# Attention's stores of query and key parts begun by GpSimd, SyncE's loads of the stacks a later step of their own

## Chip, cores and metric

One core of one Trainium2 chip runs the kernel. The metric is the device time of one execution in microseconds (us). Lower is better.

## The reference

A layer of three residual steps on `x` of 16 batches x 256 tokens x 128 channels, in float32:

```python
x = x + 0.5 * ffn(layernorm(x))
x = x + attention(layernorm(x))
x = x + 0.5 * ffn(layernorm(x))
```

The feed-forward part quantises its activations and weights in blocks of 16 to a grid of eight magnitudes with a scale per block, and is `silu(gate) * up` with 352 inner channels, then a projection back. The attention part has 16 heads of 8 channels, is causal, and is computed with a softmax over 256 keys:

```python
Q, K, V = X @ Wq, X @ Wk, X @ Wv      # split into 16 heads of 8
A = softmax(where(causal, Q K^T / sqrt(8), -inf))
Y = (A V) @ Wo + bo
```

## The kernel before, in words

Five engines have an instruction stream each, and semaphores order them. There are three phases: the first feed-forward part, attention, the second feed-forward part, each a software pipeline over the 16 batches. A phase is a list of named steps (`ATT_ORDER` for attention), and each step has a lag (`ATT_LAG`): in turn `it` of the pipeline a step works on batch `it - lag`. Every engine walks the same list and does what it has under each name. Turns 0 to 7 of attention are written out, 8 to 15 are a loop of two rounds with four turns each, the rest is written out again. Where phases overlap, the order of a turn is a text of its own, which mixes steps of both phases (`f.` marks feed-forward steps): `WARM` for attention's turns 0 to 3, `FIRST_SCORES` for turn 4. These texts hold for TensorE, VectorE, ScalarE and GpSimd; SyncE takes `ATT_ORDER` in plain turns throughout.

Queries and keys must be exact to more than bfloat16. So a batch's queries and keys (128 channels x 512 columns) are split into three bfloat16 parts, in `qk_parts`, which has two buffers that alternate by batch (`PART_TURNS`):

- step `c1`, ScalarE, line 789: the first part. It waits until the stores of the batch two before it have landed, as that is the buffer's last reader.
- step `split`, VectorE, line 1088: the rest; step `c2`, ScalarE, line 793: the second part.
- step `third`, GpSimd, line 647: the third part. In the warm-up it also waits for a step of the feed-forward quantisation.

Step `stack`, SyncE, lines 504 to 523, sends the parts to HBM (three stores a batch, line 511, in pieces of 512 B) and reads them back in another arrangement, as stacks of rows on the partitions, one tile of each of `q_stack` and `k_stack` for four batches in turn (two loads, line 519, of 576 KB each; line 521 clears two rows). It waits for the third part, for the loads of the batch before, for its own stores, and for the last transposed scores of the batch whose tile it takes.

Scores are computed twice. Steps `S0` to `S11` (TensorE line 1325, VectorE line 1098) give each row's maximum; `S0` waits for the batch's loads. Steps `nm0` and `nm1` put the negated maxima of eight heads each into two rows of `q_stack`: TensorE transposes them (line 1338), ScalarE copies them out (line 809), SyncE loads them into the stack (line 532, 8 KB). Steps `ST0` to `ST11` (TensorE line 1361, ScalarE's exponential, line 821) then compute the transposed scores with the maxima subtracted; `ST0` waits for `nm0`'s load, `ST6` for `nm1`'s. Scores to values, projection and residual follow. GpSimd besides has the attention norm's small steps (`lnE`, lines 566 to 575), `bias` (line 652), and in the feed-forward parts the rescaling of quantised values (`f.xr`, `f.hr`, line 580).

Of the kernel before, what the change touches and what calls it, by code (L numbers as in the profile page):

```python
# [15 lines left out]
T = 256  # L16
# [10 lines left out]
PARTS = 3  # L27
# [54 lines left out]
ATT_LAG = {step: lag for lag, steps in enumerate((  # L82
    "lnS lnA lnE",
    "lnN bias xT xTc qk c1 split c2",
    "third stack",
    "v",
    "S0 S1 S2 S3 S4 S5 S6 S7 S8 S9 S10 S11 ns0 nm0",
    "ns1 nm1 ST0 ST1 ST2 ST3 ST4",
# [1 line left out]
    "oT0 oT1 n0 n1 yT yTc wo wa sS sA sE",  # L90
)) for step in steps.split()}
ATT_ORDER = """
ST5 ns1 S0 ST6 AV0 oT0 nm1 n0 ST7 third lnS S1 S2
ST8 v oT1 n1 lnN ST9 lnA S3 S4 AV1 ST10 S5 yT yTc xT S6
ST11 ns0 oc0 xTc S7 ST0 wo bias S8 ST1 AV2 stack wa nm0 sS S9
ST2 S10 sA lnE ST3 qk sE c1 ST4 split AV3 oc1 c2 S11
""".split()
ATT_UNROLL = 4
PART_TURNS = 2
# [10 lines left out]
NM_BUSY = {0: 8, 1: 5}  # L110
FFN_TURN = " ".join(f"f.{step}" for step in FFN_ORDER)
WARM = """
f.hT0 f.xT lnN f.hT1 f.xq f.gu0 v xT xTc f.lnV f.gu1 qk c1 third f.hq f.h0 f.h1 lnS lnA split lnE f.xr f.lnS f.dn0 f.hr f.lnN f.dn1 c2 stack
"""
FIRST_SCORES = """
third f.hT0 f.xT lnN f.hT1 f.xq f.gu0 v xT xTc f.gu1 qk c1 f.dn0 f.dn1 f.hq f.h0 f.h1 split f.hr f.xr c2 stack
"""
FIRST_REST = "f.hT0 f.hT1 f.dn0 f.dn1 f.hq f.hr"
REST_TRANSPOSES = "f.hT0 f.hT1 f.dn0 f.dn1"
# [69 lines left out]
def first(b, n):  # L189

    return isinstance(b, int) and b < n
# [30 lines left out]
def wait_apart(eng, semaphore, n, passed):  # L222


    eng.wait_ge(semaphore, n)
    if not isinstance(n, int):
        eng.sem_inc(passed, 1)
# [34 lines left out]
def all_phases(eng, ffn1, att, ffn2, last, done=0):  # L262


    ffn1.peeled(range(done, ffn1.start))
    ffn1.loop(eng)
    weave(ffn1, att, FFN_TO_ATT)
    att.loop(eng)
    weave(ffn2, att, ATT_TO_FFN)
    ffn2.loop(eng)  # L270
    ffn2.peeled(range(ffn2.end, ffn2.stop - 1))
    for name in LAST_ORDER:
        if name in last:
            last[name]()
# [20 lines left out]
def macaron_kernel(nc, X, Wq, Wk, Wv, Wo, bo, Wg, Wu, Wd, out):  # L295
# [6 lines left out]
    N_STORED = 3  # L302
# [7 lines left out]
    with ctx:  # L310
        def sb(name, shape, dt=F32, home=ctx):
            return home.enter_context(nc.sbuf_tensor(name, shape, dt))

        def sem(name):
            return ctx.enter_context(nc.semaphore(name))
# [89 lines left out]
        q_dram = nc.dram_tensor("q_parts", (ATT_UNROLL, PARTS, D, H, T), BF16, kind="Internal").ap()  # L405
        k_dram = nc.dram_tensor("k_parts", (ATT_UNROLL, 2 * PARTS - 1, D, H, T), BF16, kind="Internal").ap()
# [11 lines left out]
        class FfnBanks:  # L418
# [28 lines left out]
        taken = {k: sem(f"{k}_taken") for k in series}  # L447
        parts1_ready, parts2_ready, parts3_ready = (
            sem("parts1_ready"), sem("parts2_ready"), sem("parts3_ready"))
        parts_stored, stacks_loaded, bias_added = sem("parts_stored"), sem("stacks_loaded"), sem("bias_added")  # L450
        nm_step, inv_ready = sem("nm_step"), sem("inv_ready")
        nm_loaded = [sem(f"nm{n}_loaded") for n in range(HALVES)]
        stored = sem("stored")
# [13 lines left out]
        passed_sp, passed_pool, passed_dve, passed_pe = sem("passed_sp"), sem("passed_pool"), sem("passed_dve"), sem("passed_pe")  # L467
# [5 lines left out]
        def _(sp):  # L473
# [25 lines left out]
            for stack, rows, ready, steps in ((q_stack, mask_q, mask_q_ready, MASK_RUN + 1), (k_stack, mask_k, mask_k_ready, MASK_RUN + 2)):  # L499
                sp.wait_ge(ready, steps)  # L500
                sp.dma_start(stack[SROWS:ROWS, :, :, :].rearrange("p s h t -> p (s h) t"),
                             rows[:, :, :].rearrange("r j t -> r (j t)").unsqueeze(1).to_broadcast([MASK_ROWS, ATT_UNROLL * H, T])).then_inc(masks_stacked, 16)

            def stack(b, s, it):


                wait_apart(sp, parts3_ready, b + 1, passed_sp)
                if not first(b, 1):
                    wait_apart(sp, stacks_loaded, 16 * N_LOADED * b, passed_sp)
                for parts, first_part, n, lo in ((q_dram, 0, PARTS, 0), (k_dram, 0, PARTS, T), (k_dram, PARTS, PARTS - 1, T)):  # L510
                    sp.dma_start(parts[s, first_part:first_part + n].rearrange("i d h t -> (d h) i t"),  # L511
                                 qk_parts[:, s % PART_TURNS, 0:n, lo:lo + T]).then_inc(parts_stored, 16)
                wait_apart(sp, parts_stored, 16 * N_STORED * (b + 1), passed_sp)
                if not first(b, ATT_UNROLL):
                    wait_apart(sp, filled["ST"], CHUNKS * (b - ATT_UNROLL + 1), passed_sp)
                part = D * H * T
                for stack, parts, apart in ((q_stack, q_dram[s], 0), (k_stack, k_dram[s], part)):
                    turns = bass.AP(parts.tensor, parts.offset, [[H * T, PARTS * D], [apart, PARTS], [1, H * T]])
                    sp.dma_start(stack[0:QROWS, s], turns).then_inc(stacks_loaded, 16)  # L519
                width = HG * P  # L520
                sp.dma_start(q_stack[QROWS:SROWS, s].rearrange("p h t -> p (h t)").rearrange("p (n w) -> p n w", w=width),
                             zeros_bf[0:NM_PARTS].rearrange("p h k -> p (h k)").unsqueeze(1)
                             .to_broadcast([NM_PARTS, H * T // width, width])).then_inc(stacks_loaded, 16)
# [26 lines left out]
        def _(pool):  # L550
# [12 lines left out]
            def inverse_std(ln, n):  # L563

                pool.wait_ge(ln.step, LNSTEPS * (n + 1))
                nc.gpsimd.tensor_tensor(ln.mean_neg[:, :], ln.mv[:, :, 0], minus_one[:, :], ALU.mult).then_inc(ln.mean_neg_ready, 1)
                at = n
                if ln.kept == 1:
                    at = 0
                    if not first(n, 1):  # L570
                        pool.wait_ge(ln.out_ready, NT * n)
                nc.gpsimd.tensor_tensor(ln.rstd[:, at, :], ln.var_eps[:, :], half_power[:, :], ALU.pow).then_inc(ln.rstd_ready, 1)
                pool.wait_ge(ln.rstd_ready, n + 1)
                pool.wait_ge(ln.mean_neg_ready, n + 1)
                nc.gpsimd.tensor_tensor(ln.shift[:, at, :], ln.mean_neg[:, :], ln.rstd[:, at, :], ALU.mult).then_inc(ln.shift_ready, 1)
# [67 lines left out]
            def third_parts(b, s, it):  # L643
                pool.wait_ge(parts2_ready, b + 1)
                if first(b, WOVEN_THIRDS):
                    pool.wait_ge(hquant.step, QSTEPS * (b + BEHIND_EXPS) + QEXPS)
                nc.gpsimd.tensor_tensor(qk_parts[:, s % PART_TURNS, 2, :], qk_rest[:, :], qk_parts[:, s % PART_TURNS, 1, :],
                                        ALU.subtract).then_inc(parts3_ready, 1)

            def bias(b, s, it):  # L650
                pool.wait_ge(aln.out_ready, NT * (b + 1))
                nc.gpsimd.tensor_tensor(x_all[:, b, :, :], x_all[:, b, :, :], bias2[:, :, :], ALU.add).then_inc(bias_added, 1)
# [23 lines left out]
                        wqk[:, n].rearrange("c d (g p i) -> c g p i d", p=2, i=HG)[:, :, half],  # L676
                        wqkvo[:, n, :].rearrange("c (g i p d) -> c g p i d", p=2, i=HG, d=D)[:, :, half]).then_inc(wqk_ready, 1)
            pool.wait_ge(bias_loaded, 16 * NT)
            pool_steps = {"lnE": lambda b, s, it: inverse_std(aln, b), "sE": lambda b, s, it: inverse_std(gln, b), "third": third_parts, "bias": bias}
            all_phases(pool, ffn1, Pipeline(ATT_ORDER, ATT_LAG, ATT_UNROLL, NB, pool_steps), ffn2, {}, 4)  # L680

        @block.scalar
# [772 lines left out]
```

## Time and profile before

| what | before |
|---|---|
| time, median of 3 runs | 473.59 us (470.81 to 474.82) |
| profiled execution: time | 472.49 us |
| profiled execution: span from the first to the last instruction | 470.6 us |
| mean granted clock of TensorE | 0.988 |
| busy in the span: TensorE, VectorE, ScalarE, GpSimd | 406.1, 407.2, 329.9, 171.1 us |
| stores of parts (line 511), issue to landing | 2.1 to 3.9 us |

The profiled execution is one run, with its time beside its span; the rest of its time lies around the first and the last instruction. Busy times are sums over stages that differ: what a stage is limited by is read from the waits and timelines of that stage. Lines are those of the kernel before.

### The profile page before, as it was taken

To read this page: it belongs to the slowest core of one execution; us is meant where nothing else is said; L and a number is where in the kernel's file an instruction comes from. 1 tells how busy PE (TensorE), PEld (TensorE's weight loads), DVE (VectorE), ACT (ScalarE), POOL (GpSimd) and SP (SyncE) were. 2 spreads that over 40 slices of the span, in tenths; PEclk is the share of its full clock that TensorE was granted. 3 is DMA by queue.
4 is the path that set the end of the run, shared out by engine and by line. 5 is a ranking of instruction groups with operands and counts; after the bars stand their busy time and mean duration, and the time that the engine had idled before them with its cause. 6 is when DMAs were issued, how large, how long until landed. Compare 5 with 4: busy or idle time off the path is not lost.

```text
span 470.6 us, 13336 instructions
## 1 busy us (share of the span) xinstructions
PE 406.1 (86%) x4054; PEld 304.7 (65%) x4062; DVE 407.2 (87%) x1100; ACT 329.9 (70%) x877; POOL 171.1 (36%) x298
## 2 busy tenths in 40 slices
PE   1769888988879999999999999979998878988886
PEld 0336666755676778887778788757654556666665
DVE  4899999999789789898888898867857989999994
ACT  4677888787643888888878888866953556666642
POOL 6465666565424223332322223100111343333431
PEclk9998999999999999999999999998999989999999
DMA  7999000002555544554344445540000000000001
GB/s 226 244 124 115 4 0 0 2 0 56 137 147 150 138 130 138 149 148 137 111 141 134 125 142 149 150 106 3 5 1 1 1 16 19 22 22 22 22 19 39
DMA packets 37488, 38.80 MB, mean 82 GB/s; under 512 B 1794, under 2 KB 34498, under 8 KB 35138
## 3 DMA queue, kind: packets, MB, share of 16 engines
q1 hardware_dynamic: 37442, 38.23, 33.1%
q8 instruction: 24, 0.39, 0.3%
q14 instruction: 22, 0.18, 0.1%
HBM read 21.91 MB, written 10.49 MB: 69 GB/s over the span
## 4 chain that ended last, share of the span: by engine, by line
PE 25%; DMA 21%; issue 20%; DVE 17%; SPq 5%; ACT 5%; POOL 5%; POOLq 0%; DVEq 0%; ACTq 0%
DMA q_stack<-zeros_bf 12%; DMA k_parts<-qk_parts 5%; PE bank L1361 4%; PE bank L1325 3%; PE bank L1388 3%; SPq L519 3%; DMA q_stack<-nmT 3%; PE bank L1210 2%; PE bank L1161 2%; ACT hq_magic L696 2%; PE bank L1211 2%; POOL hq_out L586 2%; SPq L511 2%; DVE f_h L1053 2%; DVE hq_normed L910 2%
## 5 line engine op out<-in xcount | busy, mean ns | idle before, releaser
L1098 DVE TENSOR_REDUCE nm<-bank 128x2 f32<-128x512 f32 (+1 forms) x192 | 124.3, 682 | 14.9 <-PE bank L1325 14.3
L821 ACT ACTIVATE probs<-bank 128x512 f32<-128x512 f32 x192 | 109.4, 598 | 21.1 <-PE bank L1361 18.0
L1361 PE MATMUL bank<-q_stack,k_stack 122*128 122x128 bf16 (+1 forms) x768 | 75.0, 221 | 6.4 <-DMA q_stack<-nmT 5.3
L1325 PE MATMUL bank<-k_stack,q_stack 122*128 122x128 bf16 (+1 forms) x768 | 70.8, 221 | 1.0 <-DVE nm L1098 0.9
L1361 PEld LDWEIGHTS bank<-q_stack,k_stack 122*128 122x128 bf16 (+1 forms) x768 | 51.2, 98 | 16.0 <-issue 5.9
L1210 PE MATMUL bank<-wguT,f_xT 128*128 128x352 f32 x128 | 53.7, 502 | 5.8 <-ACT f_xT L742 3.5
L1325 PEld LDWEIGHTS bank<-k_stack,q_stack 122*128 122x128 bf16 (+1 forms) x768 | 50.6, 98 | 7.7 <-issue 3.0
L1241 PE MATMUL bank<-wdT,f_hT 128*128 128x128 f32 (+1 forms) x384 | 53.5, 275 | 1.4 <-ACT f_hT L760 1.4
L1241 PEld LDWEIGHTS bank<-wdT,f_hT 128*128 128x128 f32 (+1 forms) x384 | 49.9, 191 | 6.5 <-issue 0.9
L749 ACT ACTIVATE f_silu<-bank 128x352 f32<-128x352 f32 x64 | 29.2, 456 | 31.8 <-PE bank L1211 31.6
L1211 PE MATMUL bank<-wguT,f_xT 128*128 128x352 f32 x128 | 49.7, 470 | 0.0
L580 POOL TENSOR_TENSOR xq_out<-xq_grid,xq_scale 128x256 f32<-128x256 bf16 x32 | 24.6, 769 | 49.2 <-DVE xq_grid L933 49.2
L1388 PE MATMUL bank<-probs,v_stack 128*32 128x256 f32 x512 | 41.1, 392 | 0.2 <-DVE oT L1133 0.2
L586 POOL TENSOR_TENSOR hq_out<-hq_grid,hq_scale 128x352 f32<-128x352 bf16 x32 | 25.2, 790 | 42.7 <-DVE hq_exps L919 35.8
L1197 PE MATMUL bank<-ident,xq_out 128*128 128x128 f32 x64 | 13.7, 296 | 28.9 <-POOL xq_out L580 28.0
L1053 DVE TENSOR_TENSOR f_h<-f_silu,bank 128x352 f32<-128x352 f32 x64 | 32.5, 514 | 3.7 <-ACT f_silu L749 3.6
L1232 PE MATMUL bank<-ident,hq_out 128*128 128x128 f32 (+1 forms) x192 | 32.1, 277 | 3.5 <-ACT f_hT L760 3.3
L1210 PEld LDWEIGHTS bank<-wguT,f_xT 128*128 128x128 f32 x128 | 21.9, 195 | 19.6 <-ACT f_xT L742 13.5
L1211 PEld LDWEIGHTS bank<-wguT,f_xT 128*128 128x128 f32 x128 | 25.2, 197 | 14.4 <-issue 1.5
L1197 PEld LDWEIGHTS bank<-ident,xq_out 128*128 128x128 f32 x64 | 6.6, 141 | 38.4 <-POOL xq_out L580 29.1
L1161 PE MATMUL bank<-zeros_bf 128*128 128x512 bf16 x77 | 21.1, 415 | 11.5 <-DVE w_normed L910 10.5
L742 ACT COPY f_xT<-bank 128x256 f32<-128x256 f32 x31 | 11.5, 372 | 24.5 <-PE bank L1197 24.3
(148 smaller groups left out, 907.9 us busy)
## 6 DMA issues: line engine op xcount, KB each, us to landing
q_stack<-q_parts SPq DMA_DIRECT2D x16, 576.0 KB
k_stack<-k_parts SPq DMA_DIRECT2D x16, 576.0 KB
q_parts<-qk_parts SPq DMA_DIRECT2D x16, 192.0 KB, 2.1
k_parts<-qk_parts SPq DMA_DIRECT2D x16, 192.0 KB, 2.4
v_stack<-zeros_bf SPq DMA_DIRECT2D x1, 2048.0 KB, 10.3
k_parts<-qk_parts SPq DMA_DIRECT2D x16, 128.0 KB, 2.3
out_dram<-x_all SPq DMA_DIRECT2D x15, 128.0 KB, 1.8
q_stack<-mask_q SPq DMA_DIRECT2D x1, 1536.0 KB, 23.3
```

Source lines behind the costliest of these rows:

```text
L586: nc.gpsimd.tensor_tensor(hquant.out[:, s, I * j:I * j + I].rearrange("p (n k) -> p n k", k=BLOCK), hquant.grid[:, s, I * j:I * j + I].rea ...
L821: nc.scalar.activation(probs[:, c, :], ps[:, :], ACT.Exp, scale=SCALE).then_inc(done, 1)
L1053: nc.vector.tensor_tensor(f_h[:, j, :], f_silu[:, j, :], ps.up[j][:, 0:I], ALU.mult).then_inc(h_ready[j], 1)
L1098: nc.vector.tensor_reduce(nm[:, s % NM_BUFFERS, half, j, at:at + n], ps[:, :].rearrange("p (h k) -> p h k", h=n), AX_X, ALU.max, negate=Tr ...
L1161: nc.tensor.matmul(bank[:, :], zeros_bf[:, 0, :], zeros_bf[:, :, :].rearrange("p h k -> p (h k)"), start=True, stop=True)
L1210: nc.tensor.matmul(ps.gate[j][:, 0:I], x, wguT[:, 0, :], start=True, stop=True)
L1211: nc.tensor.matmul(ps.up[j][:, 0:I], x, wguT[:, 1, :], start=True, stop=True).then_inc(gu_filled[j], 1)
L1232: last = nc.tensor.transpose(ps.hT[0:k, P * t:P * t + P], hquant.out[:, s, I * j + P * t:I * j + P * t + k], ident[:, :])
L1241: nc.tensor.matmul(out, f_hT[0:k, t, P * j:P * j + P], wdT[0:k, t, :], start=(t == 0), stop=False)
L1325: last = nc.tensor.matmul(ps[:, keys * h + P * i:keys * h + P * i + P], q_stack[0:rows, s, h0 + h, P * j:P * j + P], k_stack[0:rows, s, h0 ...
L1361: last = nc.tensor.matmul(ps[:, P * n:P * n + P], k_stack[0:rows, s, HG * g + h, P * i:P * i + P], q_stack[0:rows, s, HG * g + h, P * j:P ...
L1388: nc.tensor.matmul(ps[VW * h:VW * h + VW, 0:T], window(s, 0, h), probs[:, slot + h // 2, T * (h % 2):T * (h % 2) + T], start=(half == 0), ...
```

## The change

The three stores of a batch leave SyncE's step `stack` and become a step `store` of GpSimd, next behind `third` in `ATT_ORDER` and, in the two texts of the warm-up, behind `c2`. SyncE's `stack` keeps the loads and moves behind `nm0`. A new semaphore, `stores_seen`, lets GpSimd begin a batch's stores once SyncE has seen those of the batch before land. All five engines' other instructions stay in their order.

```diff
 ATT_LAG = {step: lag for lag, steps in enumerate((
...
-    "third stack",
+    "third store stack",
...
 WARM = """
-f.hT0 f.xT lnN ... f.hr f.lnN f.dn1 c2 stack
+f.hT0 f.xT lnN ... f.hr f.lnN f.dn1 c2 store stack
 """
...
             def stack(b, s, it):
-                wait_apart(sp, parts3_ready, b + 1, passed_sp)
+                sp.wait_ge(parts_stored, 16 * N_STORED * (b + 1))
+                sp.sem_inc(stores_seen, 1)
                 if not first(b, 1):
                     wait_apart(sp, stacks_loaded, 16 * N_LOADED * b, passed_sp)
-                for parts, first_part, n, lo in ((q_dram, 0, PARTS, 0), (k_dram, 0, PARTS, T), (k_dram, PARTS, PARTS - 1, T)):
-                    sp.dma_start(parts[s, first_part:first_part + n].rearrange("i d h t -> (d h) i t"),
-                                 qk_parts[:, s % PART_TURNS, 0:n, lo:lo + T]).then_inc(parts_stored, 16)
-                wait_apart(sp, parts_stored, 16 * N_STORED * (b + 1), passed_sp)
                 if not first(b, ATT_UNROLL):
                     wait_apart(sp, filled["ST"], CHUNKS * (b - ATT_UNROLL + 1), passed_sp)
...
+            def store(b, s, it):
+                wait_apart(pool, parts3_ready, b + 1, passed_pool)
+                if not first(b, 1):
+                    wait_apart(pool, stores_seen, b, passed_pool)
+                for parts, first_part, n, lo in ((q_dram, 0, PARTS, 0), (k_dram, 0, PARTS, T), (k_dram, PARTS, PARTS - 1, T)):
+                    nc.gpsimd.dma_start(parts[s, first_part:first_part + n].rearrange("i d h t -> (d h) i t"),
+                                 qk_parts[:, s % PART_TURNS, 0:n, lo:lo + T]).then_inc(parts_stored, 16)
```

SyncE in the loop, one turn, before: stores, loads, then the first half's row maxima (`nmT`, step `nm0`). A row is a line of the kernel, what is written and read, the shape, and the semaphores waited for.

```order
L511 DMA q_parts<-qk_parts 128x3x256 [waits stacks_loaded]
L511 DMA k_parts<-qk_parts 128x3x256
L511 DMA k_parts<-qk_parts 128x2x256
L225 REGISTER_ALU
L225 REGISTER_ALU [waits parts_stored]
L519 DMA q_stack<-q_parts 72x1x4096 [waits ST_filled]
L519 DMA k_stack<-k_parts 72x1x4096
L521 DMA q_stack<-zeros_bf 2x8x512
L225 ISA
L225 REGISTER_ALU [waits nm_taken]
L532 DMA q_stack<-nmT 2x8x256 [waits nm0_loaded]
```

The same turn now:

```order
L527 DMA q_stack<-nmT 2x8x256 [waits nm1_loaded]
L225 ISA
L225 REGISTER_ALU [waits nm_taken]
L527 DMA q_stack<-nmT 2x8x256 [waits nm0_loaded]
L505 ISA
L225 ISA [waits parts_stored]
L225 REGISTER_ALU [waits stacks_loaded]
L514 DMA q_stack<-q_parts 72x1x4096 [waits ST_filled]
L514 DMA k_stack<-k_parts 72x1x4096
L516 DMA q_stack<-zeros_bf 2x8x512
```

Both halves' row maxima now go ahead of the turn's large loads, and the stores are gone from this queue.

SyncE at the start of the scores, batch 2's step `stack` and what follows, before (the last row is batch 0's two halves of row maxima):

```order
L511 DMA q_parts<-qk_parts 128x3x256 [waits stacks_loaded,parts3_ready]
L511 DMA k_parts<-qk_parts 128x3x256
L511 DMA k_parts<-qk_parts 128x2x256
L519 DMA q_stack<-q_parts 72x1x4096 [waits parts_stored]
L519 DMA k_stack<-k_parts 72x1x4096
L521 DMA q_stack<-zeros_bf 2x8x512
L532 DMA q_stack<-nmT 2x8x256 [waits nm_taken] x2
```

The same place now (batch 0's first half, batch 2's loads, batch 0's second half, batch 1's first half):

```order
L527 DMA q_stack<-nmT 2x8x256 [waits nm_taken]
L514 DMA q_stack<-q_parts 72x1x4096 [waits parts_stored,stacks_loaded]
L514 DMA k_stack<-k_parts 72x1x4096
L516 DMA q_stack<-zeros_bf 2x8x512
L527 DMA q_stack<-nmT 2x8x256 [waits nm_taken]
L527 DMA q_stack<-nmT 2x8x256 [waits nm0_loaded,nm_taken]
```

Batch 2's loads have moved behind the first row maxima of batch 0.

GpSimd in the warm-up, from the third part of batch 0 to that of batch 1, before (`aln` is the attention norm, `xq` and `hq` the quantised inputs of the feed-forward part):

```order
L647 TENSOR_TENSOR qk_parts<-qk_rest,qk_parts 128x512 [waits hq_step,parts2_ready]
L566 TENSOR_TENSOR aln_mean_neg<-aln_mv,minus_one 128x2 [waits aln_step]
L572 TENSOR_TENSOR aln_rstd<-aln_var_eps,half_power 128x2 [waits aln_out_ready]
L575 TENSOR_TENSOR aln_shift<-aln_mean_neg,aln_rstd 128x2 [waits aln_mean_neg_ready,aln_rstd_ready]
L580 TENSOR_TENSOR xq_out<-xq_grid,xq_scale 128x256 [waits xq_step,f_xT_filled]
L580 TENSOR_TENSOR hq_out<-hq_grid,hq_scale 128x704 [waits hq_step,hT1_filled]
L647 TENSOR_TENSOR qk_parts<-qk_rest,qk_parts 128x512 [waits hq_step,parts2_ready]
```

The same piece now:

```order
L642 TENSOR_TENSOR qk_parts<-qk_rest,qk_parts 128x512 [waits hq_step,parts2_ready]
L561 TENSOR_TENSOR aln_mean_neg<-aln_mv,minus_one 128x2 [waits aln_step]
L567 TENSOR_TENSOR aln_rstd<-aln_var_eps,half_power 128x2 [waits aln_out_ready]
L570 TENSOR_TENSOR aln_shift<-aln_mean_neg,aln_rstd 128x2 [waits aln_mean_neg_ready,aln_rstd_ready]
L575 TENSOR_TENSOR xq_out<-xq_grid,xq_scale 128x256 [waits xq_step,f_xT_filled]
L575 TENSOR_TENSOR hq_out<-hq_grid,hq_scale 128x704 [waits hq_step,hT1_filled]
L652 DMA q_parts<-qk_parts 128x3x256 [waits parts3_ready]
L652 DMA k_parts<-qk_parts 128x3x256
L652 DMA k_parts<-qk_parts 128x2x256
L642 TENSOR_TENSOR qk_parts<-qk_rest,qk_parts 128x512 [waits hq_step,parts2_ready]
```

The stores of batch 0 stand behind the 704-column rescale of that turn, five instructions behind the third part they send.

## Rows read from the trace of the kernel before

**Rows 1.** The page: its first line, and the chain that ended last, by line.
```profile
span 470.6 us, 13336 instructions
...
DMA q_stack<-zeros_bf 12%; DMA k_parts<-qk_parts 5%; PE bank L1361 4%; PE bank L1325 3%; PE bank L1388 3%; SPq L519 3%; DMA q_stack<-nmT 3%; PE bank L1210 2%; PE bank L1161 2%; ACT hq_magic L696 2%; PE bank L1211 2%; POOL hq_out L586 2%; SPq L511 2%; DVE f_h L1053 2%; DVE hq_normed L910 2%
```
**Rows 2.** TensorE's waits over the whole span: total us, times, longest us.
```profile
PE bank L1361 <- DMA q_stack<-nmT: 5.3, 6, 2.8
```
**Rows 3.** Timeline of SyncE: start us, us, queue and line, out<-in, count.
```profile
111.82 0.39 SPq L511 DMA_DIRECT2D q_parts<-qk_parts  x1
112.27 1.05 SPq L511 DMA_DIRECT2D k_parts<-qk_parts  x2
...
115.06 0.88 SPq L519 DMA_DIRECT2D q_stack<-q_parts  x1
...
146.23 3.31 SPq L532 DMA_DIRECT2D q_stack<-nmT  x2
...
206.73 2.64 SPq L532 DMA_DIRECT2D q_stack<-nmT  x2
...
213.54 0.38 SPq L511 DMA_DIRECT2D q_parts<-qk_parts  x1
...
216.97 0.85 SPq L519 DMA_DIRECT2D q_stack<-q_parts  x1
...
226.38 0.38 SPq L511 DMA_DIRECT2D q_parts<-qk_parts  x1
...
309.88 27.04 SPq L532 DMA_DIRECT2D q_stack<-nmT  x6
```
**Rows 4.** Timeline of TensorE, the same columns; in brackets idle time before, releaser.
```profile
156.13 0.39 PE L1325 MATMUL bank<-k_stack,q_stack 122*128 122x128 bf16 x4
...
202.58 0.28 PE L1338 MATMUL bank<-ident_bf,nm 128*16 128x128 bf16 x2
...
213.69 0.40 PE L1361 MATMUL bank<-q_stack,k_stack 122*128 122x128 bf16 x4 [0.58 <-DMA q_stack<-nmT]
...
267.59 0.28 PE L1338 MATMUL bank<-ident_bf,nm 128*16 128x128 bf16 x2
...
279.91 0.28 PE L1338 MATMUL bank<-ident_bf,nm 128*16 128x128 bf16 x2
...
317.31 0.39 PE L1361 MATMUL bank<-q_stack,k_stack 122*128 122x128 bf16 x4 [2.77 <-DMA q_stack<-nmT]
```
**Rows 5.** Windows: length, busy us of PE, PEld, DVE, ACT, POOL, then clock, DMA share, GB/s.
```profile
213.50:226.40 12.90, 12.50 (x184) 9.98 (x184) 11.03 (x30) 10.57 (x24) 3.87 (x8) 1.00 0.47 136
...
318.00:324.00 6.00, 6.00 (x80) 4.55 (x79) 3.75 (x10) 3.65 (x8) 1.03 (x3) 0.72 0.02 4
```
**Rows 6.** Timeline of GpSimd in the warm-up.
```profile
114.67 1.38 POOL L580 TENSOR_TENSOR hq_out<-hq_grid,hq_scale 128x704 f32<-128x704 bf16 x1
...
124.04 1.38 POOL L580 TENSOR_TENSOR hq_out<-hq_grid,hq_scale 128x704 f32<-128x704 bf16 x1
...
132.75 1.38 POOL L580 TENSOR_TENSOR hq_out<-hq_grid,hq_scale 128x704 f32<-128x704 bf16 x1 [3.65 <-DVE hq_grid L933]
...
147.83 1.16 POOL L647 TENSOR_TENSOR qk_parts<-qk_rest,qk_parts 128x512 bf16<-128x512 f32 x1
```
**Rows 7.** Timeline of ScalarE in the warm-up, its first parts.
```profile
120.55 0.58 ACT L789 CAST qk_parts<-bank 128x512 bf16<-128x512 f32 x1 [0.40 <-PE bank L1300]
...
129.92 0.58 ACT L789 CAST qk_parts<-bank 128x512 bf16<-128x512 f32 x1 [0.40 <-PE bank L1300]
```
**Rows 8.** Timeline of VectorE in the warm-up, tensor_scalars.
```profile
117.64 0.29 DVE L916 TENSOR_SCALAR xq_odd<-xq_normed 128x256 int16<-128x256 int16 x1
...
124.16 1.31 DVE L903 TENSOR_SCALAR hq_scale<-hq_amax 128x44 f32<-128x44 f32 x1
...
126.89 0.53 DVE L916 TENSOR_SCALAR hq_odd<-hq_normed 128x704 int16<-128x704 int16 x1
...
135.59 0.53 DVE L916 TENSOR_SCALAR hq_odd<-hq_normed 128x704 int16<-128x704 int16 x1
```

More of the change, by code:

```diff
@@ L92 @@
 ATT_ORDER = """
-ST5 ns1 S0 ST6 AV0 oT0 nm1 n0 ST7 third lnS S1 S2
+ST5 ns1 S0 ST6 AV0 oT0 nm1 n0 ST7 third store lnS S1 S2
 ST8 v oT1 n1 lnN ST9 lnA S3 S4 AV1 ST10 S5 yT yTc xT S6
-ST11 ns0 oc0 xTc S7 ST0 wo bias S8 ST1 AV2 stack wa nm0 sS S9
+ST11 ns0 oc0 xTc S7 ST0 wo bias S8 ST1 AV2 wa nm0 stack sS S9
 ST2 S10 sA lnE ST3 qk sE c1 ST4 split AV3 oc1 c2 S11
@@ L112 @@
 WARM = """
-f.hT0 f.xT lnN f.hT1 f.xq f.gu0 v xT xTc f.lnV f.gu1 qk c1 third f.hq f.h0 f.h1 lnS lnA split lnE f.xr f.lnS f.dn0 f.hr f.lnN f.dn1 c2 stack
+f.hT0 f.xT lnN f.hT1 f.xq f.gu0 v xT xTc f.lnV f.gu1 qk c1 third f.hq f.h0 f.h1 lnS lnA split lnE f.xr f.lnS f.dn0 f.hr f.lnN f.dn1 c2 store stack
 """
 FIRST_SCORES = """
-third f.hT0 f.xT lnN f.hT1 f.xq f.gu0 v xT xTc f.gu1 qk c1 f.dn0 f.dn1 f.hq f.h0 f.h1 split f.hr f.xr c2 stack
+third f.hT0 f.xT lnN f.hT1 f.xq f.gu0 v xT xTc f.gu1 qk c1 f.dn0 f.dn1 f.hq f.h0 f.h1 split f.hr f.xr c2 store stack
 """
@@ L449, in macaron_kernel @@
             sem("parts1_ready"), sem("parts2_ready"), sem("parts3_ready"))
-        parts_stored, stacks_loaded, bias_added = sem("parts_stored"), sem("stacks_loaded"), sem("bias_added")
+        stores_seen, parts_stored, stacks_loaded, bias_added = sem("stores_seen"), sem("parts_stored"), sem("stacks_loaded"), sem("bias_added")
         nm_step, inv_ready = sem("nm_step"), sem("inv_ready")
@@ L678, in _ @@
             pool.wait_ge(bias_loaded, 16 * NT)
-            pool_steps = {"lnE": lambda b, s, it: inverse_std(aln, b), "sE": lambda b, s, it: inverse_std(gln, b), "third": third_parts, "bias": bias}
+            pool_steps = {"lnE": lambda b, s, it: inverse_std(aln, b), "sE": lambda b, s, it: inverse_std(gln, b), "third": third_parts, "store": store, "bias": bias}
             all_phases(pool, ffn1, Pipeline(ATT_ORDER, ATT_LAG, ATT_UNROLL, NB, pool_steps), ffn2, {}, 4)
```

## The prediction

> **What bounds the kernel now.** The time is one core's; the profiled execution has a span of 470.6 us [rows 1] and a time of 472.49 us, and all sums below are made against the latter. I read, in this order: the busy time by engine, the chain that ended last, TensorE's waits, SyncE's timeline, then TensorE's timeline turn by turn. In the chain the reader is to see that the loads of the stacks (named by the last of them, zeros into q_stack) hold 12% of the span and the stores 5%, SyncE's issues among them [rows 1]; in order of time these pieces fill it from 150 to 265 us, store to load to store. TensorE's waits then show that only little of it is felt there: six waits of the transposed scores (line 1361) for the load of the row maxima, 5.3 us in all, the longest 2.8 us [rows 2].
>
> SyncE's timeline explains it. In the loop it begins the stores of one batch at 213.54, the loads at 216.97 and the next batch's stores at 226.38 [rows 3]. The stores wait for the last loads to land, the loads for the stores: a ring of 12.84 us in which nothing of another engine stands. The 8 KB loads of row maxima ("nm") stand behind the large loads on the same queue; the pair begun at 206.73 is what TensorE waits for until 213.69 [rows 3, 4].
>
> What a turn takes without that ring is read from TensorE's transposes of the first half of the row maxima, one per turn: 267.59 to 279.91 is 12.32 us [rows 4]. Between 202.58 and 267.59 lie five turns, 65.01 us, or 13.00 each, and each has one wait as at 213.69. So the ring costs 65.01 - 5 x 12.32 = 3.41 us there.
>
> The sixth wait is the dear one. The nm load begun at 309.88, behind the last batch's loads, keeps TensorE idle for 2.77 us until 317.31 [rows 3, 4]. Behind this idle time, from 318 to 324 us, the granted clock has a mean of 0.72 (part of it at the lower of its levels, 1.2 in place of 2.4 GHz) while TensorE is busy for all 6 us [rows 5]: 6 x 0.28 = 1.68 us more.
>
> **The change, part by part.** *SyncE loses the stores and takes the loads behind both nm loads.* In the loop an nm load now finds no large load begun just ahead of it in its own turn. The large loads (9.4 us, 216.97 to 226.38 [rows 3]) begin right behind the first half's nm load; from there to the next such load is a turn of 12.32 us, so 2.9 us are left, and their reader, the batch's own scores two turns on, comes later still. The five late turns fall to 12.32: -3.41 us. At the end the nm load no longer waits behind the last large loads: -2.77 us, and the clock stays up: -1.68 us. The stores' three issues (0.39 us for the first, 1.05 for the other two [rows 3]) leave SyncE.
>
> *GpSimd takes three DMA issues per batch.* What one costs there no row shows. Call the three together G. Below, SyncE's own time for them, 1.5 us (111.82 to the end at 113.32 [rows 3]). Above: the three move 384 + 384 + 256 = 1024 runs of 512 B, each with a source and a destination. GpSimd makes an element in 1.38 us / 704 = 1.96 ns (its 704-element product) or 1.16 us / 512 = 2.26 ns (its third part) [rows 6]; 1024 runs at one element's time are 2.0 us, at two elements' time 4.0 to 4.6 us. The ends are 1.5 and 4.6; I take G = 3.5, nearer to the two-address rows. In the loop GpSimd is busy for 3.87 us of a turn of 12.9 [rows 5], and the bias next behind the third part has its reader six turns on; so G is hidden there beside TensorE's turn up to the 9 us that GpSimd has free, and beyond that the norm steps behind it come late by the rest.
>
> *In the warm-up the stores move later, too.* There they stand behind the rescale of the feed-forward part, not behind the third part. Batch 0's stores began at 111.82 and had landed when the loads began at 115.06, 1.74 us behind the end of their issue [rows 3]. Now they begin at 114.67 + 1.38 = 116.05 [rows 6] and land at 117.79 + G. ScalarE's first part of batch 2 reuses that buffer and waits for this store; it ran at 120.55 [rows 7]. New wait: G - 2.76 = 0.74 us. Batch 1: begin 124.04 + 1.38 = 125.42 [rows 6], landed at 127.16 + G, reader at 129.92 [rows 7]: 0.74 us again. Behind that copy on ScalarE stand the feed-forward copies and on VectorE the second part's difference, so I count it whole: +1.5 us, with bounds 0 (G = 1.5) and 3.7 (G = 4.6). Batch 2's store is next waited for by its own loads, which now come later (below).
>
> *Batch 2's loads now stand behind batch 0's first nm load.* SyncE began that one at 146.23 [rows 3]; the loads follow at about 146.9 and take 9.4 us, so they land near 156.3. The scores of batch 2 began at 156.13 [rows 4]. Batch 3's stores, begun by GpSimd at 147.83 + 1.16 = 148.99 [rows 6], now share the transfer: from 0.2 us late to 0.2 + 3.24 (a whole store, 111.82 to 115.06). I take +1.2 us.
>
> *The new semaphore* (a store waits until SyncE has seen the one before) costs nothing by these places: for batch 3 SyncE passes at about 146.9, GpSimd asks at 148.99. Were SyncE late, GpSimd's bias and norm steps would stand behind the wait.
>
> Sum: -3.41 - 2.77 - 1.68 + 1.5 + 1.2 = -5.2 us, 472.49 to 467.3. The median of the runs shown, 473.59, lies 1.1 us above the profiled execution, so the forecast is 468.4 us.
>
> **Rivals.** *R1, GpSimd's DMA work holds VectorE up.* A tensor_scalar of VectorE on 44 columns took 1.31 us, from 124.16 to 125.47, where one on 704 took 0.53; GpSimd's product ran from 124.04 to 125.42 [rows 6, 8]: it waited for GpSimd's instruction to end. If the issues of a store do the same, VectorE's next tensor_scalars at 117.64, 126.89 and 135.59 [rows 8] wait until 119.55, 128.92 and, for batch 2's store from 132.75 + 1.38 = 134.13, until 137.63: 1.9 + 2.0 + 2.0 = 5.9 us, in place of the 1.5. 472.49 - 7.9 + 1.2 + 5.9 = 471.7, as a median 472.8. For it: that row. Against: a DMA issue reads and writes no tile on GpSimd; and in the loop VectorE has hardly such instructions.
> The Trainium skill, SBUF — State Buffer, section Who interferes with whom, says that VectorE and GpSimd share one pair of ports and that whoever issues first has it for the whole instruction, with the other fully blocked; it also names descriptor writing of a DMA begun by GpSimd as blocked by VectorE. With the row at 124.16 the trace agrees for products; by that rule for stores, too, the time would be R1's.
>
> *R2, slower: GpSimd is slow to make the runs.* Place: the two waits of ScalarE in the warm-up, each G - 2.76. A wait past 2.8 us also idles TensorE as long as at 317.31 and costs its clock, 1.68 us each. From G = 5.5 the costs (2 x 2.74 + 2 x 1.68 + 1.2 = 10.1) pass the gains (7.9). At G = 7: 2 x 4.24 + 3.4 + 1.2 - 7.9 = +5.2, 477.7, as a median 478.8. For it: 1024 short runs per batch, and nothing in this trace shows GpSimd begin one. Against: two elements' time per run gives 4.6 at most.
>
> *R3, the transfers were the bound and stay it.* If stores and loads only take turns on the DMA engines, a turn needs 9.41 + 3.24 = 12.65 us whoever begins them. The loop then gains 5 x (13.00 - 12.65) = 1.75 in place of 3.41: 469.0, as a median 470.1. For it: the ring of 12.84 consists of little else. Against: over a turn the DMA engines are busy for a share of 0.47 only [rows 5], so two transfers can overlap.
> The Trainium skill, DMA: Bandwidth & Descriptors, section Issuing engines are not separate DMA queues, says that transfers begun by any engine run and interleave on the same 16 DMA engines, and that beginning them on several saves only the sequencer's time. By that rule the time would be R3's; the row of 2.77 us at 317.31 is order on one queue and is not touched by it.
>
> **How the numbers follow.** Forecast 0.52, R1 0.20, R2 0.15, R3 0.13. The forecast's own range is 465.7 (no cost: 472.49 - 7.9 + 1.1) to 471.7 (G = 4.6 and 2.3 us for batch 2). The range that should hold 8 times in 10 goes from 464.5, below the best case by the spread of the runs, to 477.0, which takes in R1, R3 and the milder half of R2. A measurement of this kernel can tell about 1% (4.7 us) from no change. Faster by more than that needs 468.85 or less, which G up to 3.7 gives: seven parts in ten of the forecast and a little of R3, 0.40. Slower by more is R2 with its upper half and R1 with a large G, 0.16. The rest, 0.44, is the same.
>
> **What would show it.** Right: 12.3 us between TensorE's first transposes of successive turns all through the loop, no wait for the nm load at the end and a clock of 1.00 there, the three issues on GpSimd taking 2 to 4.6 us, short waits of ScalarE's first part in the warm-up for the stores of batches 0 and 1, and a short one of batch 2's scores for their loads. Wrong: turns still near 12.8; tensor_scalars of VectorE that end together with GpSimd's issues (R1); waits of ScalarE past 2.8 us in the warm-up, with a lower clock behind them (R2); loads that grow by a whole store, to about 12.6 us, with the turns following (R3).

## The result, and the profile after

| | before | changed |
|---|---|---|
| median time | 473.03 us (470.81 to 474.82, 4 runs) | 466.31 us (465.27 to 469.47, 4 runs) |
| ratio to before, 95% interval | | 0.988, 0.984 to 0.993 |
| profiled execution: time, span | 472.49, 470.6 us | 469.47, 467.6 us |

The changed kernel is faster by 1.2% by the ratio; the medians themselves lie 6.7 us, or 1.4%, apart. All medians and ratios here and below leave out the executions in which the kernel before, or e5, fell into a slower state. The one profiled execution of the changed kernel lies 3.2 us above its median, so its trace shows less of the gain than the times do; its mean granted clock is 0.991, where the two runs at 465.27 and 465.45 us had 1.00. Line numbers of the changed kernel are by 5 higher in the engines behind SyncE's (scores transposed: 1366, row maxima transposed: 1343, first part: 794).

The page of the changed kernel: the span, the software queue that GpSimd's stores use, and the chain that ended last, by engine.

```profile
span 467.6 us, 13348 instructions
...
q0 software_dynamic: 2816, 8.39, 5.5%
...
PE 46%; issue 21%; DVE 16%; POOL 6%; ACT 5%; DMA 3%; SPq 1%; POOLq 0%; DVEq 0%; ACTq 0%
```

The same chain, by engine, of the kernel before:

```profile
PE 25%; DMA 21%; issue 20%; DVE 17%; SPq 5%; ACT 5%; POOL 5%; POOLq 0%; DVEq 0%; ACTq 0%
```

Before, the loads of the stacks were the largest named piece of the chain [rows 1], and DMA transfers together held 21% of the span; now they hold 3%, and TensorE 46%.

TensorE's timeline of the changed kernel: the transposes of the first half of the row maxima at six turns, and two places at which TensorE stood idle (in brackets the idle time before, and what ended it).

```profile
159.11 0.39 PE L1366 MATMUL bank<-q_stack,k_stack 122*128 122x128 bf16 x4 [0.98 <-DMA q_stack<-nmT]
...
217.73 0.27 PE L1343 MATMUL bank<-ident_bf,nm 128*16 128x128 bf16 x2
...
230.12 0.60 PE L1423 MATMUL bank<-wqkvo,yT 128*128 128x128 f32 x3 [1.47 <-issue]
...
231.79 0.27 PE L1343 MATMUL bank<-ident_bf,nm 128*16 128x128 bf16 x2
...
244.11 0.27 PE L1343 MATMUL bank<-ident_bf,nm 128*16 128x128 bf16 x2
...
256.44 0.27 PE L1343 MATMUL bank<-ident_bf,nm 128*16 128x128 bf16 x2
...
305.83 0.27 PE L1343 MATMUL bank<-ident_bf,nm 128*16 128x128 bf16 x2
...
317.42 0.28 PE L1343 MATMUL bank<-ident_bf,nm 128*16 128x128 bf16 x2
```

Turns of 12.32 and 12.33 us (231.79 to 244.11 to 256.44) stand where before had 13.00 on average [rows 4]. The one at 217.73 took 14.06, with an idle time that no wait explains. The five waits in the loop and the wait of 2.77 us at 317.31 [rows 2, 4] are gone: from 305.83 to 317.42 a turn takes 11.59. One wait for row maxima is left, 0.98 us at 159.11, in the transposed scores of batch 0.

The clock at the end, windows of the changed kernel (columns as in [rows 5]):

```profile
303.00:320.00 17.00, 16.55 (x265) 13.20 (x262) 14.75 (x37) 13.96 (x30) 1.55 (x6) 1.00 0.36 101
318.00:324.00 6.00, 5.78 (x95) 4.36 (x93) 4.59 (x13) 4.60 (x10) 1.03 (x3) 1.00 0.02 4
```

The granted clock is 1.00 where it was 0.72 [rows 5]; TensorE has no idle time of that length ahead of it any more.

The warm-up, in GpSimd's timeline (rescale of 704 columns, then the stores), VectorE's (two tensor_scalars beside them) and ScalarE's (the first parts of two batches):

```profile
115.42 1.38 POOL L575 TENSOR_TENSOR hq_out<-hq_grid,hq_scale 128x704 f32<-128x704 bf16 x1
116.75 1.00 POOL L652 DMA_DIRECT2D q_parts<-qk_parts  x1
117.75 1.52 POOL L652 DMA_DIRECT2D k_parts<-qk_parts  x2
...
126.98 0.83 POOL L652 DMA_DIRECT2D q_parts<-qk_parts  x1
127.81 1.48 POOL L652 DMA_DIRECT2D k_parts<-qk_parts  x2
```

```profile
118.40 0.28 DVE L921 TENSOR_SCALAR xq_odd<-xq_normed 128x256 int16<-128x256 int16 x1
118.60 0.52 DVE L921 TENSOR_SCALAR hq_odd<-hq_normed 128x704 int16<-128x704 int16 x1
```

```profile
122.25 0.58 ACT L794 CAST qk_parts<-bank 128x512 bf16<-128x512 f32 x1 [1.35 <-DMA k_parts<-qk_parts]
...
132.19 0.58 ACT L794 CAST qk_parts<-bank 128x512 bf16<-128x512 f32 x1 [1.06 <-DMA k_parts<-qk_parts]
```

A store costs GpSimd 2.3 to 2.5 us. It lands late: the first one's issue ends at 119.27, and ScalarE, which waits for it, starts at 122.25, 2.98 us on (from SyncE it was 1.74). The page's median from issue to landing is 4.3 to 4.5 us, where SyncE's stores had 2.1 to 2.4. ScalarE's two waits follow. VectorE's tensor_scalars at 118.40 and 118.60 ran in their usual 0.28 and 0.52 us while GpSimd was issuing.

### The profile page after: what moved, and what is told of

Same layout as the page of the kernel before. It is cut to its first block, busy times and chain, and to the rows that moved or that the text cites. A ratio compares the mean times of both kernels' runs of the same rounds, so it can differ in the third digit from the quotient of the medians.

```text
span 467.6 us, 13348 instructions
## 1 busy us (share of the span) xinstructions
PE 404.6 (87%) x4054; PEld 304.3 (65%) x4062; DVE 408.1 (87%) x1100; ACT 329.1 (70%) x877; POOL 208.0 (44%) x346
## 4 chain that ended last, share of the span: by engine, by line
PE 46%; issue 21%; DVE 16%; POOL 6%; ACT 5%; DMA 3%; SPq 1%; POOLq 0%; DVEq 0%; ACTq 0%
PE bank L1366 9%; PE bank L1330 9%; PE bank L1393 7%; PE bank L1397 3%; PE bank L1305 2%; PE bank L1166 2%; PE bank L1215 2%; POOL hq_out L581 2%; ACT hq_magic L701 2%; PE bank L1423 2%; DVE f_h L1058 2%; DMA q_stack<-nmT 2%; POOL xq_out L575 2%; PE bank L1408 2%; PE bank L1216 2%
## 5 line engine op out<-in xcount | busy, mean ns | idle before, releaser
L561 POOL TENSOR_TENSOR aln_mean_neg<-aln_mv,minus_one 128x2 f32<-128x2 f32 x16 | 3.5, 220 | 65.6 <-DVE aln_var_eps L953 65.6
```

## The experiments

All are compared with the kernel before, run beside them (its medians there: 472.27 us for e1 to e4, 470.41 for e5 to e8, 471.44 for e9 to e11), so kernels of different groups are better compared by their ratios. The table cuts the span of each profiled execution at GpSimd's rescale of 704 columns in the turn that begins batch 0's stores (A; 114.67 before [rows 6], 115.42 now), and at the first, sixth and fourteenth transposes of the first row maxima (B, C, D; 145.53, 202.58 and 304.76 before). Times are us.

| kernel | median | ratio, 95% interval | A to B | B to C | C to D | D to end |
|---|---|---|---|---|---|---|
| before | 473.03 | | 30.86 | 57.05 | 102.18 | 165.84 |
| changed | 466.31 | 0.988, 0.984 to 0.993 | 31.71 | 58.28 | 100.42 | 161.77 |
| e1_order_only | 466.73 | 0.989, 0.986 to 0.993 | 30.86 | 57.88 | 99.34 | 161.99 |
| e2_gpsimd_only | 466.84 | 0.990, 0.987 to 0.993 | 32.24 | 57.75 | 98.70 | 161.65 |
| e3_store_early | 471.31 | 0.998, 0.995 to 1.001 | 33.21 | 58.38 | 99.60 | 161.99 |
| e4_last_only | 468.98 | 0.994, 0.990 to 0.998 | 30.85 | 58.67 | 103.23 | 160.83 |
| e5_stack_late | 473.96 | 1.008, 1.003 to 1.012 | 32.21 | 61.48 | 104.27 | 163.39 |
| e6_wait_moved | 465.07 | 0.987, 0.984 to 0.991 | 32.22 | 57.21 | 98.70 | 160.82 |
| e7_six_issues | 467.41 | 0.992, 0.989 to 0.995 | 33.52 | 58.43 | 99.61 | 161.21 |
| e8_no_loop | 466.72 | 0.991, 0.988 to 0.995 | 32.24 | 57.05 | 98.70 | 161.37 |
| e9_nm_gpsimd | 468.63 | 0.994, 0.990 to 0.997 | 30.87 | 56.76 | 99.09 | 163.14 |
| e10_after_again | 466.89 | 0.990, 0.986 to 0.994 | 32.13 | 58.59 | 99.61 | 161.76 |
| e11_wait_again | 465.64 | 0.988, 0.984 to 0.992 | 32.24 | 57.07 | 98.70 | 161.65 |

A to B has to be read with TensorE's clock: in the profiled executions of e2, e3, e5, e6, e7, e8 and e11 the granted clock falls to 0.50 for a stretch near A or between A and B, in the others it doesn't. Where the instructions are the same, that is worth about 1.35 us (see the last section). So this column compares the kernel before, the changed kernel, e1, e4, e9 and e10 with each other.

### Stores on SyncE again, as a step of their own (e1_order_only)

Against the changed kernel, GpSimd's step store goes, and SyncE gets one of the same name at the same place in the order. The stores, as there, don't wait for the loads before them.

```diff
+            def store(b, s, it):
+                wait_apart(sp, parts3_ready, b + 1, passed_sp)
+                for parts, first_part, n, lo in (...):
+                    sp.dma_start(...).then_inc(parts_stored, 16)
...
-            def store(b, s, it):
...
```

> SyncE begins the stores again, but as a step of its own at the place of GpSimd's store step; the loads stay behind the first half's row maxima as in the changed kernel. Theory (the order on SyncE's queue brings the gain, GpSimd only costs): the turns stay at 12.3 us, no wait for row maxima at 315, and ScalarE's two waits for the stores in the warm-up (1.35 + 1.06 = 2.4 us in the changed kernel) go, since SyncE begins a store right behind the third part; the 0.98 us of batch 2's loads stays. 466.3 - 2.4 = 463.9, between 462.5 and 465.5. Rival (stores must leave SyncE's queue, as they would stand in line there with the loads): turns of 12.6 to 12.8 us, 5 x 0.4 = 2 us or more back, 466 to 469.

The profile has the forecast turns of 12.32 us, no wait at 315 and no wait of ScalarE for a store. ScalarE's first parts in this kernel:

```profile
121.41 0.58 ACT L789 CAST qk_parts<-bank 128x512 bf16<-128x512 f32 x1 [0.40 <-PE bank L1300]
...
130.79 0.58 ACT L789 CAST qk_parts<-bank 128x512 bf16<-128x512 f32 x1 [0.40 <-PE bank L1300]
```

So 0.40 us of each wait is TensorE's anyway, as before [rows 7], and the stores' lateness in the changed kernel is 0.95 + 0.66 = 1.61 us. Of it 0.85 us shows in the profiles (A to B, 30.86 against 31.71) and nothing in the times: 466.73 us lies in the rival's range, where the theory had 463.9, and the ratios of the two kernels are 0.989 and 0.988. Their intervals, some 1.7 us each way, could hide it. So a gain does not need GpSimd: stores that SyncE begins apart from the loads, with the loads behind the row maxima, have it too. Which of these two things counts is left to the runs below.

### GpSimd alone, loads at their old place (e2_gpsimd_only)

```diff
-ST11 ns0 oc0 xTc S7 ST0 wo bias S8 ST1 AV2 wa nm0 stack sS S9
+ST11 ns0 oc0 xTc S7 ST0 wo bias S8 ST1 AV2 stack wa nm0 sS S9
```

> GpSimd begins the stores as in the changed kernel, but SyncE's loads stand at their old place, ahead of the first half's row maxima. Theory (order): the ring of stores and loads is broken, so turns of 12.3 to 12.6 us in the loop, but the last row maxima stand behind the last loads again: an idle time of TensorE of 1.5 to 2.8 us near 315 and up to 1.7 us of clock behind it; the warm-up's 2.4 us stay, the 0.98 us of batch 2's loads goes. About 473.0 - 3.4 + 2.4 = 472.0, down to 469.5 if the last loads begin earlier than before. Rival (it is GpSimd's queue that brings the gain): 465 to 467.5.

The theory missed by 5 us: 466.84. All turns of the loop are 12.33, and there is no wait at the end, though the last row maxima stand behind the last loads as before. SyncE's timeline of this kernel at the end, and TensorE's transposed scores for which the wait was:

```profile
302.77 0.82 SPq L514 DMA_DIRECT2D q_stack<-q_parts  x1
303.63 0.84 SPq L514 DMA_DIRECT2D k_stack<-k_parts  x1
304.52 0.69 SPq L516 DMA_DIRECT2D q_stack<-zeros_bf  x1
305.31 22.02 SPq L527 DMA_DIRECT2D q_stack<-nmT  x5
```

```profile
316.45 0.40 PE L1366 MATMUL bank<-q_stack,k_stack 122*128 122x128 bf16 x4 [0.23 <-ACT probs L826]
```

The last loads begin 0.58 us ahead of that turn's transposes (303.35); in the kernel before they began at 307.37, 2.61 us behind them (304.76). So the order on the queue costs 2.77 us only where the loads are late.

### GpSimd's store directly behind the third part (e3_store_early)

```diff
-... qk c1 third f.hq ... c2 store stack
+... qk c1 third store f.hq ... c2 stack
```

The other text of the warm-up (`FIRST_SCORES`) is changed likewise.

> The changed kernel with GpSimd's store step directly behind the third part in the warm-up, too, in place of behind the rescaling. ScalarE's waits for the stores (2.4 us) should go; but GpSimd's norm steps and the rescaled values (xq_out, hq_out) of three turns come 2.3 to 3.1 us later, and TensorE waits for xq_out in these turns. Theory (the place behind the rescaling is the cheaper one): 466.3 - 2.4 + 2 or 3 x 2.3 = 468.5 to 470.8. Rival (the rescaling has slack there): 464 to 465.

471.31 us, just above the range of the first theory. GpSimd's next rescale of 704 columns starts at 116.92 in place of 115.42, the one behind it at 128.65 in place of 125.66. TensorE waits for the smaller rescale just ahead of the first of these:

```profile
117.01 0.69 PE L1202 MATMUL bank<-ident,xq_out 128*128 128x128 f32 x2 [4.51 <-POOL xq_out L575]
```

In the changed kernel this idle time is 1.98 us. The granted clock is 0.50 from 118.32 to 120.92, where the changed kernel has 1.00 at the same place in its turn. Behind the rescaling is the better place.

### Only the last batch's loads behind the row maxima (e4_last_only)

```diff
+            for it in range(att.end, att.stop):
+                if it == NB + 1:
+                    late = [name for name in ATT_ORDER if name != "stack"]
+                    late.insert(late.index("nm0") + 1, "stack")
...
```

> The kernel before, in which for the last batch alone SyncE's step stack (stores and loads) moves behind the first half's row maxima. Theory: the idle time of 2.77 us that ended at 317.31 goes, and the granted clock of 318 to 324 us is 1.00 in place of 0.72: -2.8 - 1.7 = -4.4, 473.0 to 468.6; the loop keeps its turns of about 13.0. Rival (the clock falls for another reason, or another wait takes the place): -1 to -2.8, 470.2 to 472.

468.98 us; the interval of the ratio allows 1 to 4.6 us. D to end falls by 5.0 us, some of it elsewhere: near 380 us the granted clock falls to 0.50 for a stretch in the kernel before and not in e4. At the place in question the clock stays up where it fell to 0.72 [rows 5]. The window of this kernel:

```profile
318.00:324.00 6.00, 5.78 (x100) 4.33 (x98) 5.12 (x15) 5.08 (x11) 1.03 (x3) 1.00 0.32 82
```

C to D is 103.23, no less than the 102.18 before. So row maxima ahead of late loads are one way to avoid the wait at the end; e2 showed that loads in time are another.

### The whole step behind the row maxima, ring kept (e5_stack_late)

```diff
-ST11 ns0 oc0 xTc S7 ST0 wo bias S8 ST1 AV2 stack wa nm0 sS S9
+ST11 ns0 oc0 xTc S7 ST0 wo bias S8 ST1 AV2 wa nm0 stack sS S9
```

> The kernel before with its whole step stack (stores, wait for their landing, loads) behind the first half's row maxima; the ring of stores and loads is kept, only the order against the row maxima is the changed kernel's. Ring theory (each store waits for the loads before it to land and each load for the stores, with the landing times in between; that makes the loads late, and only then they hold the row maxima up): the loads still come every 12.8 us, and their lateness adds up; the second half's row maxima stand behind the loads or behind SyncE's waits, so turns of 12.6 to 13.0 us remain, 470 to 473; the wait at 315 goes. Order theory (the row maxima only had to go ahead): 12.3 us turns, 465.5 to 467.5.

The stores move along with the loads here, and the ring is kept. This makes the kernel slower, by 0.3 to 1.2%; 473.96 us lies above the ring theory's 473, too. Most of it is lost at the start of the scores: B to C grows by 4.4 us. TensorE's waits in this kernel (total, times, longest), and the scores of batch 2 in its timeline:

```profile
PE bank L1325 <- DMA q_stack<-zeros_bf: 8.1, 8, 3.3
```

```profile
160.96 0.59 PE L1325 MATMUL bank<-k_stack,q_stack 122*128 122x128 bf16 x4 [3.33 <-DMA q_stack<-zeros_bf]
```

In the loop the row maxima are no longer waited for; the loads themselves are, by the scores of their own batch.

### One wait moved (e6_wait_moved, e11_wait_again)

```diff
                 wait_apart(sp, parts3_ready, b + 1, passed_sp)
-                if not first(b, 1):
-                    wait_apart(sp, stacks_loaded, 16 * N_LOADED * b, passed_sp)
                 for parts, first_part, n, lo in (...):
                     sp.dma_start(...).then_inc(parts_stored, 16)
                 wait_apart(sp, parts_stored, 16 * N_STORED * (b + 1), passed_sp)
+                if not first(b, 1):
+                    wait_apart(sp, stacks_loaded, 16 * N_LOADED * b, passed_sp)
```

> The kernel before with one line moved: SyncE's wait for the last batch's loads to land stands behind the stores and ahead of the loads, in place of ahead of the stores; all transfers stay on SyncE and in their order. Ring theory: the stores now go into the queue while the loads before them are still running, the two landing times lie beside each other, and a turn of stores and loads needs about 10 us, under TensorE's 12.3: turns of 12.3 us, no wait at 315, 465.5 to 468. Rival (the stores must be a step or an engine of their own, as SyncE stands between third part and row maxima otherwise): turns of 12.6 us or more, 470 to 473.

465.07 us. SyncE's timeline of this kernel, one round, and TensorE's first transposes of two turns:

```profile
202.68 0.85 SPq L519 DMA_DIRECT2D q_stack<-q_parts  x1
...
210.76 0.38 SPq L509 DMA_DIRECT2D q_parts<-qk_parts  x1
...
215.22 0.85 SPq L519 DMA_DIRECT2D q_stack<-q_parts  x1
...
223.09 0.38 SPq L509 DMA_DIRECT2D q_parts<-qk_parts  x1
...
226.60 0.84 SPq L519 DMA_DIRECT2D q_stack<-q_parts  x1
```

```profile
216.11 0.28 PE L1338 MATMUL bank<-ident_bf,nm 128*16 128x128 bf16 x2
...
228.44 0.28 PE L1338 MATMUL bank<-ident_bf,nm 128*16 128x128 bf16 x2
```

Stores now go out 8.1 us behind the begin of the loads before them, where the kernel before began them 9.4 us behind it, when the loads had landed [rows 3]. Loads follow loads by 12.54 and 11.38 us, so they keep pace with TensorE's 12.33; before, stores followed stores by 12.84 [rows 3], and by 12.66 to 13.55 over the whole loop. Neither GpSimd nor another order is needed. This is the version that the experiments point to, so it ran again beside the changed kernel:

> e6_wait_moved once more (the kernel before with one wait moved), on the chip on which the changed kernel runs: 464.5 to 466.5. If it beats the changed kernel: by 0.8 to 2 us, the warm-up's waits for GpSimd's stores (0.85 us) and the wait behind batch 2's loads (0.7 us). If these are hidden elsewhere: the same time as the changed kernel within 0.5 us.

465.64 us beside 466.89 for the changed kernel (e10). The intervals overlap (0.984 to 0.992, 0.986 to 0.994): it is faster than the kernel before clear of noise, and not shown to be faster than the changed kernel.

### Six issues for the same store (e7_six_issues)

The count of landings that is waited for doubles with the issues.

```diff
-                    nc.gpsimd.dma_start(...)
+                    for rows in (slice(0, P // 2), slice(P // 2, P)):
+                        nc.gpsimd.dma_start(...[rows], qk_parts[rows, ...])
```

> The changed kernel with each of GpSimd's three stores cut in two by partitions: six issues for the same 1024 runs of 512 B. If an issue costs GpSimd by its runs: 2.3 to 2.5 us a batch as now, and 466 to 467. If it costs about 0.75 us whatever its size: 4.5 to 4.8 us a batch, ScalarE's two waits in the warm-up grow by 2.2 us each, and 466.3 + 4.4 - 0.7 = 470, between 468.5 and 471.5.

GpSimd's timeline of this kernel, one store:

```profile
126.33 1.34 POOL L653 DMA_DIRECT2D q_parts<-qk_parts  x2
127.66 2.66 POOL L653 DMA_DIRECT2D k_parts<-qk_parts  x4
```

This is 4.0 us a batch where three issues took 2.3, which lies between the two forecasts. By these two sums an issue costs about 0.57 us (1.7 / 3) and the 1024 runs together about 0.6 us, an estimate. The time, 467.41, is within 1.1 us of the changed kernel's.

### The loop written out (e8_no_loop)

This is e1_order_only with attention's loop written out on every engine, SyncE too.

```diff
-    att.loop(eng)
+    att.peeled(range(att.start, att.end))
```

> e1_order_only with attention's loop (turns 8 to 15, two rounds) written out on every engine. In the changed kernel the turns at the loop's start and at its second round took 12.84 and 14.06 us where the others take 12.33, in e1_order_only 13.16 and 12.96, with TensorE idle for no cause that the trace names. If the loop's branches (instructions not there yet behind them) are the cause: all turns 12.3 us, 1.0 to 1.5 us less than e1_order_only, 465 to 466. If it is chance or instruction supply in straight code too: no change, 466 to 468.

In the profile the eight turns that were the loop take 12.32 or 12.33 us each, as the first theory has it; the time is that of e1_order_only, 466.72, as the second has it. This leaves open what the idle times cost outside a profile.

### Row maxima on another queue (e9_nm_gpsimd)

GpSimd's step nm0 or nm1 is SyncE's old one, with GpSimd's dma_start.

```diff
-            sp_steps.update({f"nm{n}": load_nm(n) for n in range(HALVES)})
+            pool_steps.update({f"nm{n}": load_nm(n) for n in range(HALVES)})
```

> The kernel before, with the loads of the row maxima begun by GpSimd in place of SyncE; stores, loads and their waits stay on SyncE as before, so the ring of stores and loads is kept, and only the row maxima no longer stand behind them. If the ring's lateness is felt through the row maxima alone (they stand behind the loads on one queue): no wait for row maxima in the loop or at 315, turns of 12.3 us, 465.5 to 468. If it is felt in the scores too, that is, if the loads themselves come too late: waits of the scores (line 1325) for the stacks, turns of 12.6 us or more, 469 to 473.

468.63 us, the two theories mixed. Turns are 12.3 us up to 264 us, with no wait for row maxima; behind it the scores wait for the loads, as the ring's turns of some 12.8 us have added up. TensorE's waits in this kernel:

```profile
PE bank L1325 <- DMA q_stack<-zeros_bf: 2.3, 3, 1.0
```

### The changed kernel again (e10_after_again)

> The changed kernel once more, for its time beside that of e11 and for a second profile. 465 to 468; the turns at the loop's start and second round (12.84 and 14.06 us in its first profile, with no cause named) will be nearer to 12.33 in most executions, if they are chance; if they come from the kernel they stay near 14.

466.89 us. The two turns took 13.38 and 13.23 us: above 12.33 again, and not near 14, as neither forecast has it.

## Why the prediction came out as it did

The forecast, 468.4 us, is 2.1 us above the median, inside the range. Faster by more than 1% was the case that came; the prediction gave it 0.40, against 0.44 for no change. By its steps:

**The loop, -3.41.** C to D fell by 1.76 us only, from 102.18 to 100.42; without the 1.73 us that one turn took too long it is 98.69. In e2, e6, e8 and e11, which have no such turn, it is 98.70, so the ring was priced rightly. It was also named rightly as the cause, but the step "SyncE loses the stores and takes the loads behind both nm loads" put the gain on both halves. The loads' place gives nothing in the loop: e2 has all of the gain with the loads at their old place, and e5, with the new place and the ring kept, is slower. There the scores do wait for their loads, against the step's "comes later still", which holds in the changed kernel. Stores that don't wait for the loads to land give all of it, by GpSimd (e2), by a step of SyncE (e1, which has the loads' new place too), or by one wait put behind the stores (e6).

**The end, -2.77 and -1.68.** D to end fell by 4.07, against 4.45. The reason given, "the nm load no longer waits behind the last large loads", is enough by itself: in e4 that order alone takes the wait away. But it is not needed, which the step did not see: in e2 and e6 the load still stands behind them, and there is no wait, as the loads come in time. The clock's share held: 1.00 in place of 0.72, in the changed kernel and in e4, and in no other profile here does the clock fall near that place.

**GpSimd's issues, G = 3.5.** It was 2.3 to 2.5, and the landing behind them took about 3.0 in place of 1.74. The two errors cancel, which is luck: issue begin to ScalarE's start is 116.75 to 122.25, 5.5 us, forecast 3.5 + 1.74 = 5.24. ScalarE was late by 0.95 and 0.66, forecast 0.74 each. The forecast counted this whole, as +1.5. At B 0.85 us of it is left (30.86 to 31.71), and 1.27 in the second profile (32.13); how the rest was made up ahead of the first scores no run tells.

**Batch 2, +1.2.** The reader was another than forecast. Batch 2's scores don't wait for their loads; batch 0's transposed scores wait, 0.98 us, for its second half of row maxima, which stand on the queue behind those loads. The turn grew by 0.72 us (12.40 to 13.12). The step had looked at the loads' own reader alone.

**Rival R1** is out: VectorE's tensor_scalars ran at their usual length while GpSimd issued, so what the row at 124.16 shows for a product does not hold for the issues. The Trainium skill, SBUF — State Buffer, section Who interferes with whom, lets VectorE block the descriptor writing of such a DMA; whatever that cost is inside the 0.80 to 1.00 us of the first issue of a store.

**Rival R2** is out, with G at 2.3 to 2.5 against its 5.5.

**Rival R3** is out as it was priced: a turn doesn't need 12.65 us for its transfers, 12.33 is enough in e6 with all of them on SyncE. What the ring of 12.84 held was waits for landing, one behind the other. The Trainium skill, DMA: Bandwidth & Descriptors, section Issuing engines are not separate DMA queues, has it that transfers begun by several engines share the same DMA engines and that only issue time is saved. The runs agree: e1, with the stores on SyncE, and the changed kernel, with them on GpSimd and all else in the same order, have ratios of 0.989 and 0.988. R3's time did not follow from that: on the same engines the transfers of a turn fit into 12.33 us.

**What was not foreseen** is extra time in the turn that enters the loop and in the last turn of its first round: 0.51 and 1.73 us over a turn of 12.33 in the changed kernel's first profile, 1.05 and 0.90 in its second. In the first profile the idle 1.47 us at 230.12 has no releaser. Without these 2.24 us the profiled gain of 3.0 us of span would be 5.2, which is the forecast sum. This is luck in part: the two costs came out smaller (0.85 and 0.72 against 1.5 and 1.2), and 0.75 us were lost ahead of A (114.67 to 115.42), where the change does nothing. That the median fell by more than the sum is not explained beyond the clock of the profiled run.

## What to carry to other kernels

Where a transfer is issued only once another has landed, and that one only once the first has, add up the landing times: such a ring can limit a loop while the DMA engines are half idle. Look first for a wait that stands ahead of an issue and is needed only at the use, and move it there; a new engine, a new semaphore and a new order gave no more here. And where a small load waits behind a large one, ask whether the large one is itself late before the queue is reordered.

## What the hardware showed beside this

Time without a named cause. The turn that enters the loop and the last turn of its first round took longer than 12.33 us in the profiles with the loads behind the row maxima (changed kernel twice, e1, e3, e7: 1.5 to 2.2 us for both together), and not with the loads ahead of them (e2, e6, e11), with the row maxima on GpSimd (e9) or with the loop written out (e8). But e5, with the loads behind the row maxima too, has 12.32 and 12.68 us there, so this place alone does not explain it. In the changed kernel instruction loads (queues q8 and q14) fall into the stretch from 227 to 229 us, just ahead of the idle time, while the large loads run; that they held each other up is only argued. What it is worth outside a profile is not shown: the ratios of e1 and e8, 0.989 and 0.991, have intervals of some 1.7 us each way.

A lower clock in the warm-up. From the rescale at A to the next one, e5 took 10.72 us (114.65 to 125.37) where the kernel before took 9.37 [rows 6], with the same instructions on every engine in that stretch. Here the windows name the cause (columns as in [rows 5]; the kernel before, then e5):

```profile
116.07:118.67 2.60, 2.14 (x12) 1.52 (x11) 2.60 (x10) 1.72 (x6) 0.00 (x0) 1.00 0.61 151
```

```profile
116.05:118.65 2.60, 2.60 (x8) 1.62 (x6) 2.60 (x10) 1.19 (x4) 0.00 (x0) 0.54 0.61 176
```

In e5 TensorE's granted clock is 0.54 there, most of the stretch at 1.2 in place of 2.4 GHz, and 8 matmuls lie in it, where the kernel before has 12. Ahead of it TensorE had stood idle for 2.00 us, until 114.74. But it had done so for 1.93 us in the kernel before and for 2.00 in e10, without a fall, so what decides between two executions is not shown. A difference of a microsecond between two profiled executions is to be read with the granted clock of the stretch beside it.
